# A transformer with causal, ternary, differential and expert stages: the differential attention's first block of queries in two passes over half of the keys each

**Profile.** How to read it: one execution, slowest core, us unless ns; L and a number is a source line. 1 busy time by engine, 2 the same in 40 slices (tenths; PEclk the granted TensorE clock), 3 DMA queues, 4 the chain that set the end, 5 groups by cost and what they waited for, 6 DMA issues and landing times.

```text
span 820.6 us, 22322 instructions; the slowest of 8 cores (811.4 to 820.6 us)
## 1 busy us (share of the span) xinstructions
PE 747.9 (91%) x7832; PEld 424.0 (52%) x7832; DVE 601.8 (73%) x1472; ACT 550.9 (67%) x1059; POOL 177.9 (22%) x284
## 2 busy tenths in 40 slices
PE   4599999999989999999899999988999779998996
PEld 2354465655545555645555555543553324444996
DVE  3789889898888998878999988932162799970433
ACT  2257858879877878986877878792242117899552
POOL 1213123224313321503331531230010000201000
PEclk9769999999999999999999999998999958999999
DMA  5454312010100210100210010020112120000000
GB/s 108 123 151 151 95 28 79 3 44 4 44 2 21 66 46 3 28 18 10 79 45 2 20 53 2 9 79 6 33 41 88 52 58 3 2 2 2 1 8 7
DMA packets 38487, 33.16 MB, mean 40 GB/s; under 512 B 6896, under 2 KB 33520, under 8 KB 38128
## 3 DMA queue, kind: packets, MB, share of 16 engines
q1 hardware_dynamic: 38384, 31.74, 14.0%
HBM read 16.23 MB, written 0.26 MB: 20 GB/s over the span
## 4 chain that ended last, share of the span: by engine, by line
PE 67%; DVE 13%; issue 8%; ACT 7%; DMA 2%; SPq 2%; POOL 0%; POOLq 0%; ACTq 0%; DVEq 0%
PE psum L1260 17%; PE psum L1202 10%; DVE parts L1638 8%; PE psum L1215 8%; PE psum L1381 7%; ACT probs L1541 4%; PE psum L1314 4%; PE psum L1322 4%; PE psum L1231 3%; PE psum L1344 2%; PE psum L1448 2%; PE psum L1457 2%; SPq L876 2%; DVE diff_parts L1638 2%; PE psum L1285 2%
## 5 line engine op out<-in xcount | busy, mean ns | idle before, releaser
L1541 ACT ACTIVATE probs<-psum 128x512 f32<-128x512 f32 (+1 forms) x736 | 376.2, 588 | 93.2 <-PE psum L1231 48.6
L1638 DVE TENSOR_REDUCE parts<-psum 128x4 f32<-128x512 f32 (+2 forms) x640 | 362.4, 613 | 38.7 <-PE psum L1202 19.5
L1202 PE MATMUL psum<-k_buf,q_buf 64*128 64x512 bf16 (+3 forms) x896 | 196.9, 349 | 17.0 <-DVE parts L1638 3.8
L1260 PE MATMUL psum<-probs,v_aug 128*18 128x256 f32 (+3 forms) x2816 | 191.0, 385 | 8.6 <-ACT probs L1541 6.9
L1215 PE MATMUL psum<-q_buf,k_buf 64*128 64x256 bf16 (+3 forms) x1408 | 188.4, 275 | 3.2 <-DMA q_buf<-maxT 1.6
L1202 PEld LDWEIGHTS psum<-k_buf,q_buf 64*128 64x128 bf16 x896 | 61.9, 95 | 114.0 <-ACT probs L1541 35.7
L1231 PE MATMUL psum<-eye,later 64*128 64x128 bf16 (+1 forms) x1280 | 113.8, 209 | 0.0
L1260 PEld LDWEIGHTS psum<-probs,v_aug 128*18 128x18 f32 x2816 | 64.9, 97 | 73.6 <-ACT probs L1541 23.2
L1215 PEld LDWEIGHTS psum<-q_buf,k_buf 64*128 64x128 bf16 x1408 | 72.1, 94 | 53.5 <-ACT probs L1541 21.5
L1231 PEld LDWEIGHTS psum<-eye,later 64*128 64x128 bf16 x1280 | 85.2, 97 | 20.7 <-issue 2.6
L1077 POOL CAST max_bf<-neg_max 128x8 bf16<-128x8 f32 (+1 forms) x56 | 11.1, 198 | 243.5 <-DVE neg_max L1648 243.5
(11 more groups left out here) (156 smaller groups left out, 794.3 us busy)
## 6 DMA issues: line engine op xcount, KB each, us to landing
k_buf<-k_part SPq DMA_DIRECT2D x36, 128.0 KB, 2.4
q_buf<-q_part SPq DMA_DIRECT2D x60, 64.0 KB, 2.0
q_buf<-q_part SPq DMA_DIRECT2D x24, 128.0 KB, 2.4
k_buf<-k_part SPq DMA_DIRECT2D x48, 64.0 KB, 2.0
f<-in_layer_f SPq DMA_DIRECT2D x8, 256.0 KB, 3.4
th<-in_tern_h SPq DMA_DIRECT2D x2, 1024.0 KB, 7.2
f<-in_moe_w SPq DMA_DIRECT2D x8, 256.0 KB, 3.3
th<-in_moe_w SPq DMA_DIRECT2D x8, 256.0 KB, 3.4
```

Source lines behind the costliest of these rows:

```text
L1202: mm = nc.tensor.matmul(b[:, col:col + m], queries_of(u)[rows, pair, r * P:(r + 1) * P], k_buf[rows, u.layer % 2, pair, kb * HALF:kb * HAL ...
L1260: mm = nc.tensor.matmul(bank(PV_BANK)[32 * h:32 * h + SUMS, c0:u.W], v_augs[u.layer % 2][:, j, u.team // 2 * TEAM + h, (HD + 1) * u.part:( ...
L1541: nc.scalar.activation(probs[:, at % PROBS, 0:u.seen(i)], b, ACT.Exp).then_inc(A["exp_done"], 1)
L1638: taken = nc.vector.tensor_reduce(parts[:, r, h, c:c + m // P], b[:, col:col + m].rearrange("p (c k) -> p c k", k=P), op=ALU.max, axis=AX.X)
```

**Old kernel.**

- median of 3 runs: 823.56 us (822.14 to 823.96)
- the profiled execution: 822.38 us, span 820.6 us on the slowest core (core 0)
- spans of the 8 cores: 811.4 to 820.6 us, granted clock 0.963 to 0.972
- TensorE: 747.9 us busy, 91%
- VectorE: 601.8 us, 73%
- ScalarE: 550.9 us, 67%
- POOL: 177.9 us, 22%

**Computes.**

```python
x = LN(x + four_causal_layers(x))            # 16 heads of 8, ALiBi, T = 1024, D = 128, exact gelu FFN
h = silu(x @ w1.T * s1) * (x @ w2.T * s2)    # ternary network, hidden 512
h = gelu(h @ h1.T * sh1); h = gelu(h @ h2.T * sh2)
x = LN(x + h @ w3.T * s3)
q, k, v = heads(x @ Wq.T + bq), heads(x @ Wk.T + bk), heads(x @ Wv.T + bv)
a1 = softmax(q[:8] @ k[:8].T * hd**-0.5);  x1 = a1 @ v[:8]      # not causal: every query, all 1024 keys
a2 = softmax(q[8:] @ k[8:].T * hd**-0.5);  x2 = a2 @ v[8:]
x = LN(x + concat([x1 - lv * x2, x2]) @ Wp.T + bp)
x = LN(x + top1_of_8_experts(x))             # 128 -> 512 -> 128, tanh gelu
```

**Modification.** Block 0 of the differential attention becomes two passes: units 24 to 27 over the first 4 key tiles, units 28 to 31 over the last 4, each with 8 banks of scores, 8 exponentials and 2 groups of value matmuls. Block 1 (now units 32 to 35) stays one pass over all keys. A first-pass unit is a whole unit: it finds its own maximum, exponentiates and accumulates into its own sums, which `copy_out` leaves in `o_first`. `sum_up` (POOL) keeps the maximum that was used, in `shifts`. A later unit's queries still hold the first maximum's row when it is searched (its scores wait for that `max_rows`), so `found` takes the minimum with 0 and adds the first one's value: a running maximum. SP's `max_rows` of the later pass waits until the first pass's exponentials of that team are done. `fall` (POOL) takes the difference of both maxima, `weigh` (ScalarE) its exponential, and `normalise` of the later stack multiplies the first pass's sums by it and adds them (two more POOL operations) before it divides, always with `pow` on POOL. The stacks of first-pass units have `evac`, `turn_out` and `copy_out` but no `normalise`.

For that, `hidB` is a list: half 0 in 4 slots of `probs`, half 1 in `hids[0]`, a buffer of the causal layers. Exponentials wait for `w3(0, *)` only; in the planner all transposed scores of the differential attention wait for the last gelu of `h2` (1). The first pass's values need `pv(0)` only. `diff_parts` is gone; all differential units share the two places of the last causal block's `parts`, so that `maxima` of unit n comes after `found(n - 2)` in the plan. `search` and `ahead` are gone; units are planned in their order.

```diff
-    blocks += [(DIFFERENTIAL, 1, b, b * HT // 2, HT // 2) for b in range(2)]
+    blocks += [(DIFFERENTIAL, 1, b, b * HT // 2, HT // 2, keys) for b, keys in ((0, (0, HT)), (0, (HT, QT)), (1, (0, QT)))]
...
+                needs += [("max_rows", n - TEAMS)] if u.later else []
...
-            add("DVE", ("maxima", n, i), price, [("score", n, i)], 5, signals=("ring_free",), frees=("score", n, i))
+            add("DVE", ("maxima", n, i), price, [("score", n, i)] + ([("found", n - 2)] if n >= 2 else []), 5, signals=("ring_free",),
+                frees=("score", n, i))
...
+        add("DVE", ("found", n), 0.22 + 0.1 * u.later, ready + was + before, 0, signals=("max_found",) * (1 + u.later))
...
+        if u.first or u.later:
+            add("POOL", ("sum_up", n), 0.15, [("split", n)], 1, signals=("summed",))
...
+        add("SP", ("max_rows", n), 0.6, [("max_out", n)] + ([("exp", n - TEAMS, len(u.st) - 1)] if u.later else []), 0, lands=2.1)
...
+            tern = [] if u.causal else [("g2", 1, FT - 1)]
+            add("PE", ("turned", n, i), 0.012 + u.seen(i) / 2400 + 0.08 * masked, [("max_rows", n)] + tern, 9, signals=("st_full",),
...
-            tern = [("w3", 1, 1)] if not u.causal and u.index == last_causal + 1 else []
...
+                    needs += [("pv_out", int(not u.first))]
...
+        if u.later:
+            mine = [("sum_up", m) for m in (n - 1, n, n - 1 - TEAMS, n - TEAMS)]
+            add("POOL", ("fall", g), 0.2, mine, 2, signals=("fallen",))
+            add("ACT", ("weigh", g), 0.25, [("fall", g)], 4, signals=("weighed",), table="exp")
+            add("POOL", ("normalise", g), 1.6 + 1.32 * u.nt, [("copy_out", g), ("weigh", g), ("copy_out", g - 2)], 2,
...
-        hidB = probs[:, 0:2 * FT].rearrange("p n t -> p (n t)").rearrange("p (f t) -> p f t", f=FT)
+        hidB = [probs[:, 0:FT], hids[0][:]]
...
+                    if u.later:
+                        before = units[n - TEAMS]
+                        sp.wait_ge(A["exp_done"], before.st0 + len(before.st))
...
+                nc.gpsimd.tensor_tensor(first, first, worth[:, u.team // 2].unsqueeze(3).broadcast_to([P, nt, STACK, HD + 1]),
+                                        ALU.mult).then_inc(A["o_step"], 1)
+                nc.gpsimd.tensor_tensor(sums, sums, first, ALU.add).then_inc(A["o_step"], 1)
...
-                    if not u.causal and u.blk == 0 and u.team == 0 and i == 0:
-                        e.wait_ge(C["full"], value("full", ("w3", 1, 1)))
+                    if u.first and u.team == 0 and i == 0:
+                        e.wait_ge(C["full"], max(value("full", ("w3", 0, i)) for i in range(2)))
...
+                def weigh(g):
+                    nc.scalar.activation(worth[:, i], worth[:, i], ACT.Exp).then_inc(A["weighed"], 1)
...
+                    if u.later:
+                        nc.vector.scalar_tensor_tensor(out=mine, in0=mine, scalar=0.0, in1=shift_of(units[n - TEAMS]),
+                                                       op0=ALU.min, op1=ALU.add).then_inc(A["max_found"], 1)
```

More of the change, by code:

```diff
@@ L118, in __init__ @@
         self.tile0, self.nt, self.W = tile0, nt, nt * P
-        self.keys = tile0 + nt if self.causal else QT
+        self.key0, self.keys = (0, tile0 + nt) if self.causal else keys
+        self.first, self.later = not self.causal and self.keys < QT, self.key0 > 0
         self.first_diag = tile0 if self.causal else QT
@@ L576, in attend @@
         add("PE", ("turn_out", g), 0.22 * u.nt, [("evac", g)], 2, signals=("ring_full",), takes=True)
-        add("DVE", ("copy_out", g), 0.15 + u.nt * 0.076, [("turn_out", g)] + ([("normalise", g - 2)] if g >= 2 else []), 2,
+        first = units[last_causal].stack + 1
+        before = ([g - 2] if g < first + 2 else [g - 4] if g < first + 4 else [g - 2]) if g >= 2 and not u.first else []
+        add("DVE", ("copy_out", g), 0.15 + u.nt * 0.076, [("turn_out", g)] + [("normalise", b) for b in before], 2,
             signals=("ring_free",), frees=("turn_out", g))
-        if u.team == TEAMS - 1:
+        if u.first:
+            return
+        if u.later:
[3 more added lines that the diff above has]
+            add("POOL", ("normalise", g), 1.6 + 1.32 * u.nt, [("copy_out", g), ("weigh", g), ("copy_out", g - 2)], 2,
+                signals=("o_step",) * 3 + ("normed",))
+        elif u.team == TEAMS - 1:
             add("DVE", ("recip", g), 0.15, [("copy_out", g)], 0, signals=("o_recip",))
@@ L942, in parts_of, with shift_of, sums_of @@
         def parts_of(u):
-            if not u.causal and u.blk == 0:
-                return diff_parts[:, u.team]
-            return all_parts[u.blk if u.causal else -1][:, u.index % 2]
+            return all_parts[u.blk if u.causal else -1][:, u.index % 2, :, :, 0:u.keys - u.key0]
+        def shift_of(u):
+            return shifts[:, int(u.later), u.team // 2, :, :, u.part]
+        def sums_of(g):
+            u = units[2 * g + 1]
+            return o_first[:, u.team // 2] if u.first else o_sum[:, g % 2, 0:u.nt]
         def own_cols(h):
@@ L1079, in split, with sum_up, fall @@
                     nc.gpsimd.tensor_tensor(halves[:, :, 1], nm, halves[:, :, 0], ALU.subtract).then_inc(A["max_ready"], 1)
+                def sum_up(n):
+                    u = units[n]
+                    halves = max_bf[:, n % 2, 0:8 * u.nt].rearrange("p (h l a t) -> p h l a t", h=2, l=2, a=2)
+                    g.wait_ge(A["max_ready"], value("max_ready", ("split", n)))
+                    nc.gpsimd.tensor_tensor(shift_of(u).rearrange("p t (a h) -> p h a t", h=2), halves[:, :, 0], halves[:, :, 1], ALU.add)\
+                        .then_inc(A["summed"], 1)
+                def fall(g_):
+                    u = units[2 * g_ + 1]
+                    i = u.team // 2
+                    g.wait_ge(A["summed"], max(value("summed", ("sum_up", m)) for m in (u.index - 1, u.index)))
+                    after, before = (shifts[:, part, i].rearrange("p t h s -> p t (h s)") for part in (1, 0))
+                    nc.gpsimd.tensor_tensor(worth[:, i], after, before, ALU.subtract).then_inc(A["fallen"], 1)
                 def normalise(g_):
@@ L1254, in values @@
                         elif u.team == 0:
-                            pe.wait_ge(R["pv_out"], 4)
+                            pe.wait_ge(R["pv_out"], value("pv_out", ("pv_out", int(not u.first))))
                     for j in js:
@@ L1661, in copy_out @@
                     v.wait_ge(A["ring_full"], value("ring_full", ("turn_out", g)))
-                    if g >= 2:
-                        v.wait_ge(A["normed"], value("normed", ("normalise", g - 2)))
+                    before = [b for b in range(g % 2, g, 2) if not units[2 * b].first]
+                    if before and not u.first:
+                        v.wait_ge(A["normed"], value("normed", ("normalise", before[-1])))
                     src = bank_of(("turn_out", g))[:, 0:u.W].rearrange("p (t h c) -> p t h c", t=u.nt, h=TEAM)
-                    nc.vector.tensor_copy(o_sum[:, g % 2, 0:u.nt], src[:, :, :, 0:SUMS]).then_inc(A["ring_free"], 1)
+                    nc.vector.tensor_copy(sums_of(g), src[:, :, :, 0:SUMS]).then_inc(A["ring_free"], 1)
                 def recip(g):
@@ L1853, in mixed @@
                 def mixed(b):
-                    v.wait_ge(A["normed"], max(value("normed", ("normalise", u.stack)) for u in units if not u.causal and u.blk == b))
+                    v.wait_ge(A["normed"], max(value("normed", ("normalise", u.stack)) for u in units if not u.causal and not u.first and u.blk == b))
                     v.wait_ge(S0["lambda_step"], 7)
```

85 lines of the change are left out of this document (46 added, 39 removed).

**Outcome.** The kernel now needs 0.6% less time.

The changed kernel took **818.55 us** (median of four runs, 817.11 to 894.49) against 823.03 of the kernel before (four runs, 822.14 to 823.96). Some executions, as the one of 894.49, show a lower granted clock on some cores and are at least 14 us longer: the first median holds this one, all ratios and all later medians leave them out. The ratio is 0.994, with a 95% interval of 0.9919 to 0.9961: the change is faster by 0.6%, clear of noise, and 818.55 lies in the range. But the gain is 4.5 us (4.9 by the ratio) where 7.5 was forecast. On a second chip, where it ran again beside some of the experiments, it took 818.42 against 822.01, ratio 0.9963 (0.9947 to 0.9979).

What follows compares the result with a forecast made beforehand. VectorE's searches, then ScalarE's drain of exponentials, were taken to set the experts' start: last `found` 734.6 + 4.15 + 8.5 - 0.7 = 746.55 in place of 754.0, 7.5 us less, so 816.0 us; range 808.5 to 822.

Steps and rivals of the forecast that it cites:

- The mechanism: Differential attention: 32 exponentials, 17.0 us of ScalarE, move ahead of the second half's keys; experts start 7.5 us earlier.
- the hole: 644.4 to 665.8 us, last gelu to first score against second keys: ScalarE busy only 2.75 of 21.4 us.
- The step on SyncE: SP's new `max_rows` wait for first-pass exponentials holds nothing up, as the keys' DMAs stand ahead of it.
- The gate has rank 6 and stays behind: Block 0's ending: 2.45 us goes ahead of the last searches, but its gate runs after them.
- The step from the last `found` to the experts: End of attention: 4.15 us to the first exponential, 8.5 for 16 exponentials, less 0.7; ScalarE not late.
- The sum: Forecast 136.1 us from the first matmul of the keys' projection for h = 0 to the experts' first matmul.
- 4.6 + 1.0: Delay of the last `found`: 4.6 us of VectorE work gained ahead of it, plus second keys 1.0 us later.
- ScalarE stays the bound, larger gain: Rival at the drain: VectorE's added work is hidden, gain 12.1 or 14.5 us, limit 17.0; chance 0.14.
- Late second keys: Rival: first-pass work in in-order queues delays second keys 3 to 6 us over the estimate, 819.5 to 822; chance 0.08.
- The min-and-add waits for POOL: Rival in later-pass `found`: the new instruction waits for POOL's `pow`, adding 3 to 5 us, 819 to 821; chance 0.03.
- Not issued in the hole, slower: Rival: below 16 early exponentials (k) ScalarE decides again; with none, 825.8 us; chance 0.07.

Runs made afterwards that it cites:

- keys-first run: Changed kernel with SyncE issuing all second-half key transfers ahead of the second half's projected queries: 814.64 us, ratio to before 0.993.
- more VectorE work: Changed kernel with three extra reductions ahead of each `found` of the last eight units: 820.48 us, ratio to before 0.9985.
- transpose ahead: Changed kernel with the last unit's maxima transposed ahead of unit 34's last two value groups: 816.90 us, ratio to before 0.9946.
- gate late: Changed kernel with block 0's gate planned after the last `found`: 818.29 us in a single execution, no ratio.
- keys first, transpose ahead, gate late: Changed kernel with second keys ahead of queries, last maxima's transpose ahead of two value groups, block 0's gate after the last `found`: 816.17 us, ratio 0.9941.
- ending late: Changed kernel with block 0's residual, and so its norm, route and gate, planned after the last `found`: 818.7 us, ratio to before 0.9969.
- repaired kernel: Changed kernel with second keys ahead of queries and the last maxima's transpose ahead of unit 34's last two value groups: 814.29 us, ratio to before 0.9917.
- kernel without early exponentials: Changed kernel with both list edits (keys, transpose) and the first pass's exponentials held until the second keys: 818.97 us, ratio to before 0.9958.

**Why the prediction was right, and where it was not.**

**The mechanism held.** ScalarE's start moved into the hole, the granted clock stayed at 1.00 from 640 to 680 on core 0, the last `found` moved later and the drain behind it halved (24.95 to 12.6). Block 0's `route` stands ahead of the last search, as forecast. The chain to the last projection became 0.8 longer, forecast 1.0; that is net of what the clock gave back, as a projection's two matmuls took 1.12 us (at 659.90) where they took 2.07. The stretch 612.8 to 644.4 kept its length; the first exponential came at 649.5, not 646 (this core's last gelu was 1.0 later too; the transposed scores stood behind a 2.02 us group of `w3` in TensorE's list, and the table load of 1.28 came on top, which the sum had moved into the hole without adding it to the start), and 24 in place of 32 ran before the keys.

**The step on SyncE failed.** "The keys' DMAs stand ahead" was said of the new wait; I had not asked which other transfers stand among them. Three of the queries did, and the first score against the second keys came at 670.11, past the 670 that the prediction named as a sign of being wrong. Price: 2.8 us of the last `found` and, at an equal clock, of the end (2.0 in the mean), shown by the keys-first run.

**"The gate has rank 6 and stays behind" failed.** Rank decides only among what is ready when an engine is free; the planner had VectorE free ahead of the last `found`. Price: 1.65 us of the `found`, and nothing of the end, as the next step shows.

**The step from the last `found` to the experts failed.** The prediction let the last maximum set the end: "ScalarE is not late: unit 34's exponentials end near 736", 1.4 us after the last `found` at 734.6. They ended at 741.8, 3.2 us after it, and the last unit's scores or its transpose stand behind unit 34's value groups in TensorE's list. So the end hangs on the maximum of the unit before the last. Measured on cores at the full clock:

| us | from unit 34's `found` to the experts | from the last `found` to the experts |
|---|---|---|
| the changed kernel | 23.8 | 12.6 |
| keys first | 23.8 | 12.6 |
| more VectorE work | 23.8 | 12.2 |
| transpose ahead | 23.24 | 12.07 |
| keys first, transpose ahead | 23.24 | 12.07 |
| gate late (transpose ahead by the planner) | 23.24 | 13.7 |
| keys first, transpose ahead, gate late | 23.24 | 13.7 |
| ending late | 26.3 | 15.8 |

But for the ending-late run, where block 0's ending too stands in the lists, the first column changes with the place of the transpose and with nothing else. The second gives back, microsecond for microsecond, what the last `found` alone gains. That its 12.07 lies beside the forecast's 11.95 is luck.

**The sum.** 136.1 was forecast for the stretch, 140.0 came. The keys' order accounts for 2.8 at an equal clock, the transpose for 0.5, and the remaining 0.5 (136.6) is open. On the way a term was too large: with keys first and gate behind, the last `found` is at 50.8 + 72.1 = 122.9 us from the stretch's start, 4.2 after before's 118.7, where 4.6 + 1.0 had been put down. The 1.4 between weren't pulled apart.

**The rivals.** *ScalarE stays the bound, larger gain*: no run went beyond 136.6. *Late second keys*: they came at 670.11 in place of 666 to 668, but through SyncE's queue; the chain up to the last projection, where the rival had seen first-pass work in the way, was 0.8 longer, less than forecast. *The min-and-add waits for POOL*: the four took 0.17 us each. None of them met a `pow`: the nearest began at 697.91, 3.3 us after the last of them. The rule of the Trainium skill, SBUF — State Buffer, Who interferes with whom, on two SBUF inputs was thus not put to the test here. *Not issued in the hole, slower*: its sum for k = 0, 825.8, would be a ratio of 1.003; 0.9968 (0.9945 to 0.999) was measured. I had let ScalarE's drain start where before's did, at 677.30, but holding the exponentials back doesn't bring that late start back.

**What to carry to other kernels.**

When a bound moves, look for the next one in the order of the lists, not in busy shares: here a repair of SyncE's list (2.8 us at an equal clock) and one of TensorE's (0.5) brought nearly as much as the change itself (3.7), and neither counted in the kernel without early exponentials. Ask of each wait that is to move what stands ahead of it in its own queue and what that waits for. Before pricing work on an engine, find the one instruction of it on which the end hangs: 2.26 us added up to unit 34's maximum cost 2.3 to 2.4, while 0.38 added behind it, or 1.65 taken away there, changed nothing. And compare core by core before explaining a mean: 0.85 us that looked like a list giving back were six cores at a lower clock.

**What the runs showed of the hardware.**

Small reductions cost less than their rows say: one of 64 columns shows 0.21 us, but three in a row delay the next instruction by 0.38, 0.13 each, and of 32 columns 0.09 each. A dependent one doesn't overlap: the min-and-add began 0.21 us after the reduction it reads.

The granted clock fell once more, after the hole. Windows of after:
```profile
670.00:680.00 10.00, 8.32 (x72) 3.18 (x70) 9.44 (x19) 4.58 (x10) 0.59 (x3) 1.00 0.07 17
680.00:690.00 10.00, 9.27 (x63) 3.05 (x63) 8.19 (x18) 5.22 (x11) 1.41 (x7) 0.66 0.01 2
```
A clock of 0.66 is 1.2 of 2.4 GHz for two thirds of the window; TensorE had been busy 8.3 us in the ten before. A group of 16 value matmuls took 1.91 us at 686.95 and 1.06 at the full clock. In the repaired kernel the windows 670 to 680 and 680 to 690 show 0.87 and 0.96. In the window of 0.66 VectorE waited 1.39 us for scores at 685.71. What part of the repaired kernel's gain this is wasn't measured by itself.

It fell on some cores of one execution and not on others, with the same program: from the last `found` to the experts the keys-first run had 1.00 on two cores and 0.88 on six, and that step took 12.6 and 13.7 us.
